# Issuing the last weight casts after the last stores and the shared weights have landed

## The diff under test

The casts that are left at the end are issued after four waits: for the stores of all normed rows, for the stores of all sums, and for the loads of the first and the third shared weight (`ws1`, `ws3`). Their number, their data and their order stay as they are, and so does what waits for them.

```diff
@@ gpsimd_program, behind the loop over the own tiles
                     pool.wait_ge(s["yn_rdy"], t - 2)
                 root(t, mv4[:, t % 3, :], rn4[:, t % 3, :], s["ve4"], s["rs4"], s["nm4"])
 
+
+            pool.wait_ge(s["st_x"], 16 * NO)
+            for i in range(2):
+                pool.wait_ge(spill[i], 16 * len(range(i, NO, 2)))
+            pool.wait_ge(s["ld_s1"], 16)
+            pool.wait_ge(s["ld_s3"], 16)
             for n in p.casts(GT):
                 cast_next(n)
             pool.reg_mov(bound_x, NO * 128 - 1)
```

## What the kernel has to compute

```python
x = x + layernorm(retention_attention(layernorm(x)))   # x: (2, 8192, 1024) f32, 16 heads
xf = layernorm(x)
weights, idx = gate(xf)                  # top 2 of 16 experts, by softmax scores in 4 groups
h = silu(xf @ We1[e] + be1[e]) * (xf @ We3[e] + be3[e])
y = sum over the 2 chosen e of weight * (h @ We2[e] + be2[e])
z = (silu(xf @ ws1 + bs1) * (xf @ ws3 + bs3)) @ ws2 + bs2     # shared weights, every token
x = x + layernorm(y + z)
```

## The kernel as it stood

| | before |
|---|---|
| time, median of 3 (lowest to highest) | 1422.61 us (1415.46 to 1423.06) |
| profiled execution; its span | 1432.67 us; 1431.0 us (core 5) |
| spans, cores 0 to 3 | 1413.9, 1412.7, 1286.8, 1363.2 us |
| spans, cores 4 to 7 | 1430.4, 1431.0, 1314.0, 1417.4 us |
| core 5: first shared matmul; first gather of expert weights; first expert matmul | 777.77; 859.18; 908.87 us |
| core 5: DMA share at 700 to 750, 800 to 850, 850 to 900 us | 1.01, 0.00, 0.37 |
| core 5: PE busy at 700 to 750, 800 to 850 us | 0.00, 50.00 us |
| core 7: first gather of tokens; first expert matmul | 961.1; 982.82 us |

### Its profile

The page is one execution under the profiler, slowest core; times in us unless marked ns, Lnnn a source line. Parts: engine busy times, 40 slices in busy tenths (PEclk is TensorE's granted clock), DMA queues, the critical chain, the costliest instruction groups (busy, mean ns, idle before and its releaser), DMA issues.

```text
span 1431.0 us, 23000 instructions; the slowest of 8 cores (1286.8 to 1431.0 us)
## 1 busy us (share of the span) xinstructions
PE 1081.9 (76%) x7911; PEld 635.4 (44%) x7911; DVE 646.4 (45%) x1126; ACT 379.6 (27%) x534; POOL 451.1 (32%) x587
## 2 busy tenths in 40 slices
PE   0599999999699899981003999898879877789740
PEld 0255555555355455550002444775657554553210
DVE  1266765666365566651000582232323322236873
ACT  1122324353335344331001112332223222221111
POOL 2145543444254353544000001243324232312211
PEclk9999999999899999995555999999999988899975
DMA  7648988799889979789995005699999999707995
GB/s 154 122 96 173 154 157 109 113 146 129 144 117 134 154 154 140 116 130 172 119 198 128 1 1 206 222 324 342 324 325 327 336 334 326 246 6 254 297 285 169
DMA packets 64976, 264.05 MB, mean 185 GB/s; under 512 B 12397, under 2 KB 27501, under 8 KB 54786
## 3 DMA queue, kind: packets, MB, share of 16 engines
q0 software_dynamic: 34288, 185.29, 61.3%
q1 hardware_dynamic: 30546, 77.00, 17.4%
HBM read 302.70 MB, written 104.66 MB: 285 GB/s over the span
## 4 chain that ended last, share of the span: by engine, by line
PE 50%; DMA 25%; another core or an unknown queue 9%; DVE 6%; issue 5%; ACT 2%; POOL 1%; SPq 0%; DVEq 0%; ACTq 0%; POOLq 0%
PE PU L609 19%; DMA ydr<-y_sb,yix 9%; PE PU L841 7%; DMA out<-xo 6%; DMA xrow<-xln 6%; PE PU L621 4%; PE PS L855 4%; PE PU L782 3%; DMA wv_sb<-wv 3%; PE PU L676 3%; PE PT L598 2%; PE PS L782 2%; PE PO L855 2%; PE PS L631 1%
## 5 line engine op out<-in xcount | busy, mean ns | idle before, releaser
L841 PE MATMUL PU<-xT,wslot 128*128 128x256 bf16 (+1 forms) x2048 | 185.2, 253 | 0.7 <-ACT comb_fm L989 0.7
L841 PEld LDWEIGHTS PU<-xT,wslot 128*128 128x128 bf16 x2048 | 165.9, 100 | 26.5 <-issue 6.2
L598 PE MATMUL PT<-ident,xln 128*128 128x128 bf16 x424 | 34.3, 227 | 159.5 <-ACT xln L958 119.6
L609 PE MATMUL PU<-wk_sb,xfm 128*128 128x512 bf16 x576 | 135.2, 384 | 20.0 <-DMA wk_sb<-wk 20.0
L531 POOL DMA_INDIRECT wslot<-st,lix x32 | 32.0, 1001 | 363.5 <-DVE tix L1333 183.2
L609 PE MATMUL PU<-wv_sb,xfm 128*128 128x512 bf16 x576 | 135.4, 385 | 6.1 <-DMA wv_sb<-wv 6.1
L1387 DVE SCALAR_TENSOR_TENSOR he<-PU,wslot,sil 128x256 bf16<-128x256 f32 (+1 forms) x128 | 52.8, 421 | 167.6 <-ACT sil L1013 154.2
L1013 ACT ACTIVATE sil<-PU,wslot 128x256 bf16<-128x256 f32 (+1 forms) x128 | 52.9, 424 | 279.3 <-PE PU L841 251.9
L466 POOL TENSOR_TENSOR k_tm<-ropeA,ropeB 128x512 bf16<-128x512 f32 x72 | 91.1, 1266 | 83.7 <-DVE ropeB L1057 83.7
L598 PEld LDWEIGHTS PT<-ident,xln 128*128 128x128 bf16 x424 | 28.8, 101 | 173.2 <-issue 163.9
L855 PE MATMUL PS<-wslot,he 128*128 128x512 bf16 x264 | 77.5, 435 | 36.0 <-DVE he L1387 21.5
(11 more groups left out here) (224 smaller groups left out, 1781.1 us busy)
## 6 DMA issues: line engine op xcount, KB each, us to landing
st<-wpk POOLq DMA_DIRECT2D x48, 1024.0 KB, 17.8
xt<-x_all SPq DMA_DIRECT2D x36, 512.0 KB, 8.1
yg<-ydr SPq DMA_DIRECT2D x17, 1024.0 KB, 10.0
xscr<-xt SPq DMA_DIRECT2D x17, 512.0 KB, 15.8
xo<-xscr SPq DMA_DIRECT2D x17, 512.0 KB, 5.4
out<-xo SPq DMA_DIRECT2D x17, 512.0 KB, 6.5
sst<-ws POOLq DMA_DIRECT2D x6, 1024.0 KB, 12.3
ws_sb<-sst SPq DMA_DIRECT2D x3, 2048.0 KB, 81.5
```

Of the source, the lines that this page charges most:

```text
L598: last = pe.transpose(PT[:, c, :], src[:, c * 128:(c + 1) * 128], ident[:, :])
L609: last = pe.matmul(bank[:, :], xfm[:, pair, c, side * 128:(side + 1) * 128], wsb[w][:, c, hf * 512:(hf + 1) * 512], start=(c == 0), stop=( ...
L841: last = pe.matmul(PU[n % 3][:, l * 256:l * 256 + nt], w[:, l, c, ic * 128:(ic + 1) * 128], xT[:, k % 2, c, 0:nt], start=(c == 0), stop=(c ...
```

## Expected

DMA engines bound the kernel where the change acts; core 7, then slowest, goes from 1417 by about 46 to 1371 us, less 10 for the profiled execution's excess over the median: 1361 us, range 1338 to 1390.

## Timing with the edit

The edit saved 4.1% of the run time.

The changed kernel took 1364.43 and 1357.90 us in its undisturbed executions; the kernel before had a median of 1420.70 us of 4 (1415.46 to 1423.06). The ratio is 0.9586, with a 95% interval of 0.9522 to 0.9650. Two more executions (1391.13 and 1422.00 us) had the cores of one die at a lower clock throughout; they and the like of them are left out of every ratio and median here.

The account below looks back on a forecast made before the run.

Parts of the forecast that it names:

- What bounds the kernel there: Core 5's 103.82 us stall before the last normed rows: DMA engines full, chain waiting for a small store behind shared weights.
- The size of the stall: Core 5: 5.5 MB, about 20 us stay of 104, gain some 80 us; core 7 gains about 46, core 4 more.
- The price of the late casts: Under the shared layer, 12 casts at some 7 us each take about 85 us; a few us of gather delay hidden.
- the tightest: Core 4, with 14 casts, was taken to have the least room for casts ending later against the routing.
- The slower outcome: Casts alone on the queue need some 18 us each, core 4's experts start late: about 1440 us; slower 0.04.
- which core is slowest: After the change core 7, stalling 59.35 us before and gaining about 46, is slowest: 1417 becomes 1371 us.

## Afterwards

### Why the prediction was right, and where it was right for a wrong reason

**Main cause.** The casts that are left, 8 to 14 of 1 MB by core, were issued just as the last small transfers of the chain were still to move: on core 5, 5.48 MB of shared weights, sums and normed rows. In turns with the casts, packet for packet (1428 against 1424 from 680 to 760 us), those got 14.6% of the engines; SyncE spent 39 us on issuing the store ahead of the decisive one, this store of 256 KB then took 67.1 us to land, and core 5's TensorE stood still for over 100 us. With the casts issued behind that store the stretch from GpSimd's last sum to the first matmul of the shared layer fell from 117.2 to 34.4 us on core 5, and the time by 4.1%. A kernel in which the casts wait for nothing but this one store has the whole gain (1357.91 us against 1423.44 before, ratio 0.9521), while one in which they wait for the shared weights and not for the stores keeps about half of it (1392.62 us), and with half of the casts issued where they had been before it is 1390.42 us.

**What bounds the kernel there.** The step held that the DMA engines were full and that the chain waited for a small store behind the weights. Right: from 666 to 770 us the casts' queue took 79.1% and SyncE's 19.9% of the engines. That the store stood behind the weights was not enough of a cause by itself: with the loads put behind the last stores and the casts left in place the kernel took 1426.25 us, since now the weights were held up, for up to 96.6 us.

**The size of the stall.** The step said that some 5.5 MB and 20 us would stay of core 5's 104, a gain of 80 us, 46 on core 7, and more on core 4. Measured: 5.48 MB, at 19.9% of 104 us that is 20.7 us of the engines; the stretch became shorter by 82.8 us on core 5, 46.9 on core 7 and 122.7 on core 4. Core 5, forecast to end near 1350 us, ended at 1322.8: its last sum came 10.5 us earlier, and its expert stage was 10.4 us shorter, for which the step had no term.

**The price of the late casts.** The step said 7 us for each and a delay that is hidden. In the new place 12 casts took 95.6% of 98 us, 7.8 us each, and the first gather on core 5 came 13 us later behind the first shared matmul; the first expert matmul did not (131.0 us behind it, before 131.3), nor on core 4, which had been called the tightest (148.4, before 147.6). The slower outcome, casts that need 18 us each once they run alone, did not come.

**The step that failed: which core is slowest.** The time was derived from core 7: 1417 less 46 is 1371, and less 10 for the profiled execution's distance from the median, 1361. Core 7 ended at 1325.2 us. The slowest were core 1 with 1362.7 and core 3 with 1360.3 us, on the die for which no end had been worked out. In the profiled executions the difference lies in the expert stage, from the first expert matmul to the first of the second shared layer, which the step had left as it was: on core 7 it went from 340.3 down to 296.4 us, on core 3 from 289.0 to 330.2, on core 1 from 364.3 to 394.4. Core 3, with the same share of tiles as core 7 and a stall shorter by 45.5 us, so gained 3 us over all. Core 1's sum: 79.2 us of the stall, less 8.4 since its last sum came later, less 30.1 in the expert stage, and 9.3 gained in the shared layer and after the expert stage, give the 50.0 us between 1412.7 and 1362.7. The predicted time was near by luck: core 7 gained twice what was forecast, and two cores that had not been reckoned with happened to end near 1361 us.

**Was that the casts' doing?** No: the profiled execution of the kernel before was unlike the others on record. In eleven more executions of the unchanged kernel, taken beside the experiments, core 7 took 1348.4 to 1367.6 us (median 1358.6) where the profiled one has 1417.4, and core 3 1384.3 to 1397.6 us (median 1391.6) where it has 1363.2; the slowest was core 1 (median 1419.0 us) or core 4. Against these medians core 7 gained 33.4 us, core 3 31.3 and core 1 56.3, each 13 to 23 us less than its stretch lost. The lengths of the expert stage say the same: with only the loads moved behind the stores, and the casts in their old place, it was 325.3 us on core 3 and 295.2 on core 7, and in all five profiles other than that of the kernel before, core 3 lies between 321 and 331 us and core 7 between 290 and 299. Why the one profiled execution stood the other way round, and where the 13 to 23 us went, was not tried. Core 3 and core 7 of the changed kernel, and core 3 before, at the end of the expert stage (window in us, its length, busy us and count of PE, PEld, DVE, ACT, POOL; granted clock, DMA share, GB/s):

```profile
1160.00:1200.00 40.00, 30.79 (x321) 22.59 (x319) 10.22 (x25) 9.10 (x20) 12.18 (x12) 0.83 0.09 30
...
1160.00:1200.00 40.00, 34.91 (x476) 28.93 (x475) 16.02 (x35) 14.99 (x30) 18.28 (x18) 0.98 0.08 24
...
1200.00:1240.00 40.00, 34.90 (x475) 29.09 (x474) 16.03 (x35) 14.96 (x30) 18.28 (x18) 0.98 0.08 23
```

With the DMA engines all but idle, the longer stage (core 3 after) has 321 matmuls in 40 us at a mean granted clock of 0.83, and the shorter ones (core 7 after, core 3 before) 476 and 475 at 0.98. Whether the clock or the rhythm of the matmuls comes first is not shown.

### What to carry to other kernels

Before a burst of bulk transfers is issued, look at what small transfer the chain needs next and whether it has landed: here one wait, for a store of 256 KB, was worth 4 to 5%, and reordering the queue of the small transfers without holding the bulk back was worth nothing. Bulk that is needed only later belongs into the stage in which the DMA share is 0, and its end is compared with what needs it, which left 13 us of delay harmless here. When the slowest core is forecast from one profile, the stages behind the change vary by core and by execution too: core 7 of the unchanged kernel took 1417.4 us in the profiled execution and 1348.4 to 1367.6 in eleven others. The spans of the cores in several executions show it before the forecast is made.

### What the runs showed of the hardware that was not expected

On core 5 of the kernel before, from 666 to 770 us, a packet of a cast from f32 to bf16, HBM to HBM, held a DMA engine for 0.76 us and one of the plain loads and stores for 0.13 us, and from 680 to 760 us the two queues moved 1424 and 1428 packets: the share went by packets, and so 85.9 and 14.6% by time. A queue of small packets beside the casts moved 5.48 MB in those 104 us, and 6.62 MB in 74.5% of 30 us without them. The 0.76 us is a mean: it was 1.06 us from 680 to 720 us and 0.56 from 740 to 760. Alone on the engines, in the changed kernel, the casts were no quicker: 0.87 us a packet (95.6% of 98 us on 16 engines, over 1728). A store's lead over the casts did not settle by itself whether it got through: with 4.9 us of lead the next store followed after 17.8 us, with 1.1 us after 50.7, and with 4.7 us, in the kernel whose casts wait for the weights alone, the store took 57.2 us to land.
